# First attention of a two-layer program on one Trainium2 core: two heads per step in the upper and lower rows of TensorE

## The chip, the cores and the metric

The program runs on one core of a Trainium2 chip. Its time is device microseconds from start to end of one execution. Engines are called PE (TensorE matmuls), PEld (its weight loads), ACT (ScalarE), DVE (VectorE), POOL (GpSimd) and SP (the queue that issues DMAs). PSUM has eight banks; a 128x512 fp32 tile fills one.

## What is computed

The input x is 4 sequences of 2048 tokens with 256 features. Layer 0 adds to x a gated recurrence and an attention with routed heads; layer 1 adds a causal attention with 16 small heads and a channel mix. The change is in the attention of layer 0 alone:

```python
top_vals, top_idx = jax.lax.top_k(dist, K)              # K = 4 of 16 heads, for each of the 4 sequences
Qk = take(Q, idx) * g;  Kk = take(Kt, idx) * g;  Vk = take(V, idx) * g     # head width dh = 64
scores = jnp.einsum('bksd,bktd->bkst', Qk, Kk) / jnp.sqrt(jnp.float32(dh))
attn = jax.nn.softmax(scores, axis=-1)                  # over all 2048 keys, no mask
out = jnp.einsum('bkst,bktd->bksd', attn, Vk)
```

That is 4 x 4 = 16 units (sequence, head), each with 2048 queries, 2048 keys and width 64.

## The kernel before, in words

The stages run one after the other: `recurrence`, `route`, `project0`, `attend0`, `between`, `attend1`, `close`. `project0` writes queries and keys of every unit to memory as a high and a low part (`qk_hi`, `qk_lo`), so that fp32r matmuls of high x high, high x low and low x high give nearly fp32 scores.

`attend0` (line 600) handles one unit at a time in blocks of 512 queries: 16 x 4 = 64 blocks. Each engine runs its own program of these blocks, written out by hand in `body`, eight blocks to a turn of a hardware loop; semaphores alone tie the engines together. In a block, x counts 16 tiles of 128 keys. For each x:

- **Scores** (line 736): the three products are 192 rows of contraction. They are packed in two matmuls of 96 and 97 rows (`qa`/`ka`, `qb`/`kb`); the 97th row adds minus the maximum of each query. Output `score_ps[x % 3]`, keys on partitions, queries on columns.
- **exp** (line 778): ACT reads the bank and writes `probs[x % 8]`.
- **Maxima** (line 703): one matmul for the block two later (`far`), queries on partitions, into one of three banks `chunk_ps`; DVE reduces it to a maximum (line 819). After 16 of these, a transpose (line 747) turns the maxima into a row, DVE copies it, SP moves it by DMA to the 97th row.
- **Weighted sums** (line 711): `pv_ps[half] += v[x].T @ probs[x]` in fp32, even x in columns 0 to 63 of the array, odd x in 64 to 127. They are issued in batches of 2, 4, 4 and 6 at x = 4, 8, 12 and 15. An fp32 matmul shows as two records.
- **Sums of exp**: POOL adds 11 of the 16 tiles (line 801), DVE 5 (line 832), and DVE adds both (line 839).
- **Fold** (lines 722 and 723), for the block before (`prev`), at x = 4 to 7: a matmul with the matrix `fold` turns `u` (the copy of `pv_ps`, line 782) and adds its two halves, another turns the sums. DVE scales and writes `out` (line 848).

PSUM: three score banks, three maxima banks, `pv_ps`, `fold_ps`.

## Time and profile before

| | |
|---|---|
| runs | 4264.47, 4293.97, 4295.19 us (median 4293.97) |
| span of the profiled execution | 4287.0 us, mean granted TensorE clock 0.955 |
| busy: PE, PEld | 3941.9 us, 1989.4 us |
| busy: DVE, ACT, POOL | 3158.5, 2368.2, 1390.9 us |
| `attend0`, first maximum to last fold | 411.8 to 1822.2 us |

The profiled execution's time is shown as its span alone; the median of the runs is 7.0 us above it. A matmul's record includes the time that its data take through the array, so records overlap and the distance of starts says more than the mean duration. The time of one execution is the sum of its stages, so what a change in `attend0` is worth is read from that stage.

### The profile page before, as it was taken

Reading aid. Unit: us, or ns where it says so; the run is one execution under the profiler, and the core shown is the slowest. Engines: PE = TensorE matmul, PEld = TensorE weight load, DVE = VectorE, ACT = ScalarE, POOL = GpSimd, SP = SyncE. Lnnn points to the kernel's source line nnn. Section 1 sums busy time; section 2 is a strip of 40 time slices with the busy share of each in tenths; the row PEclk is TensorE's granted clock in tenths of the full one; section 3 lists DMA queues with packets and bytes.
Section 4 is the critical chain, followed back from the end, with each engine's and each line's share of the span. In section 5 each row is a group of like instructions: output and inputs, shape, how many; then the busy total and the mean of one; then the engine's idle time right before and its main releaser. Section 6 shows DMA issues by size and latency. Waiting matters only on the chain. (4 is left out here: it accounts for less than half of the span.)

```text
span 4287.0 us, 81390 instructions
## 1 busy us (share of the span) xinstructions
PE 3941.9 (92%) x20496; PEld 1989.4 (46%) x20496; DVE 3158.5 (74%) x6537; ACT 2368.2 (55%) x4299; POOL 1390.9 (32%) x1837
## 2 busy tenths in 40 slices
PE   7576999999999999979996999999999999999998
PEld 3265555555555555557774233333333333333326
DVE  7655787777777777647775888887878787887851
ACT  7632555555555555523331466666667676676672
POOL 1100556565666656634442111111111111111110
PEclk9887999999999999989997799999999999999999
DMA  4366211122111311045545223323322122223207
GB/s 143 104 225 233 71 41 42 42 66 52 42 42 43 75 42 41 7 140 172 169 160 128 43 45 45 45 46 45 46 37 39 32 42 40 46 46 47 46 6 239
DMA packets 304725, 323.14 MB, mean 75 GB/s; under 512 B 135162, under 2 KB 253050, under 8 KB 296058
## 3 DMA queue, kind: packets, MB, share of 16 engines
q1 hardware_dynamic: 304250, 317.57, 30.3%
q8 instruction: 206, 3.38, 0.4%
q14 instruction: 269, 2.20, 0.2%
HBM read 182.89 MB, written 125.83 MB: 72 GB/s over the span
## 5 line engine op out<-in xcount | busy, mean ns | idle before, releaser
L1483 ACT ACTIVATE attend_probs<-attend_score_ps 128x512 f32<-128x512 f32 (+3 forms) x2560 | 1203.4, 541 | 653.9 <-PE attend_score_ps L1438 645.1
L1527 DVE TENSOR_REDUCE attend_part<-attend_chunk_ps 128x1 f32<-128x512 f32 x1536 | 991.2, 682 | 88.4 <-PE attend_chunk_ps L1409 84.7
L778 ACT ACTIVATE attend_probs<-attend_score_ps,attend_scale_u 128x512 f32<-128x512 f32 x1024 | 700.9, 688 | 539.6 <-PE attend_score_ps L736 497.6
L1409 PE MATMUL attend_chunk_ps<-attend_ks,attend_qs 96*128 96x512 bf16 (+3 forms) x2560 | 915.8, 365 | 76.5 <-DMA attend_v<-v 36.4
L1438 PE MATMUL attend_score_ps<-attend_qs,attend_ks 97*128 97x512 bf16 (+3 forms) x2560 | 892.5, 356 | 46.5 <-issue 22.7
L819 DVE TENSOR_REDUCE attend_part<-attend_chunk_ps 128x1 f32<-128x512 f32 x1024 | 675.1, 683 | 296.5 <-PE attend_chunk_ps L703 296.1
L801 POOL TENSOR_TENSOR attend_sum_p<-attend_sum_p,attend_probs 128x512 f32<-128x512 f32 x576 | 761.5, 1322 | 311.6 <-ACT attend_probs L778 272.5
L1511 POOL TENSOR_SCALAR_AFFINE_SELECT attend_probs<-attend_probs 128x128 f32<-128x128 f32 x1024 | 295.7, 292 | 1591.7 <-ACT attend_probs L1483 1569.7
L1532 DVE CUSTOM_DVE_ANT_0 attend_masked_out<-attend_chunk_ps,program_upper 128x128 f32<-128x128 f32 (+3 forms) x1024 | 490.6, 486 | 233.2 <-PE attend_chunk_ps L1409 217.3
L1409 PEld LDWEIGHTS attend_chunk_ps<-attend_ks,attend_qs 96*128 96x128 bf16 x2560 | 249.9, 98 | 856.5 <-DVE attend_part L1527 409.1
L1421 PE MATMUL attend_pv_ps<-attend_probs,attend_v 128*32 128x512 f32 (+3 forms) x5120 | 610.7, 549 | 0.5 <-POOL attend_probs L1511 0.5
L711 PE MATMUL attend_pv_ps<-attend_probs,attend_v 128*64 128x512 f32 x2048 | 495.9, 605 | 0.0
L736 PE MATMUL attend_score_ps<-attend_qa,attend_ka 96*128 96x512 f32 x1024 | 452.9, 442 | 9.0 <-issue 8.8
L703 PE MATMUL attend_chunk_ps<-attend_ka,attend_qa 96*128 96x512 f32 x1024 | 418.9, 414 | 26.9 <-DMA attend_v<-v 24.5
L736 PE MATMUL attend_score_ps<-attend_qb,attend_kb 97*128 97x512 f32 x1024 | 407.9, 398 | 0.0
L1438 PEld LDWEIGHTS attend_score_ps<-attend_qs,attend_ks 97*128 97x128 bf16 x2560 | 251.1, 99 | 219.0 <-ACT attend_probs L1483 60.2
L736 PEld LDWEIGHTS attend_score_ps<-attend_qa,attend_ka 96*128 96x128 f32 x1024 | 195.7, 191 | 199.9 <-issue 167.0
L703 PEld LDWEIGHTS attend_chunk_ps<-attend_ka,attend_qa 96*128 96x128 f32 x1024 | 198.9, 195 | 100.5 <-DVE attend_part L819 32.0
L801 POOL TENSOR_TENSOR attend_sum_p<-attend_probs 128x512 f32<-128x512 f32 x64 | 81.8, 1277 | 480.5 <-ACT attend_probs L778 302.9
L711 PEld LDWEIGHTS attend_pv_ps<-attend_probs,attend_v 128*64 128x64 f32 x2048 | 124.2, 136 | 232.2 <-issue 175.1
L832 DVE TENSOR_TENSOR attend_sum_v<-attend_sum_v,attend_probs 128x512 f32<-128x512 f32 x192 | 208.8, 1088 | 14.2 <-ACT attend_probs L778 10.0
L736 PEld LDWEIGHTS attend_score_ps<-attend_qb,attend_kb 97*128 97x128 f32 x1024 | 194.9, 190 | 23.1
(200 smaller groups left out, 4101.0 us busy)
## 6 DMA issues: line engine op xcount, KB each, us to landing
parts<-between_parts SPq DMA_DIRECT2D x96, 256.0 KB, 2.5
attend_qs<-parts SPq DMA_DIRECT2D x96, 256.0 KB, 8.2
attend_ks<-parts SPq DMA_DIRECT2D x96, 256.0 KB, 18.1
qk_hi<-project_hi SPq DMA_DIRECT2D x32, 512.0 KB, 4.2
qk_lo<-project_lo SPq DMA_DIRECT2D x32, 512.0 KB, 5.4
o<-attend_out SPq DMA_DIRECT2D x128, 128.0 KB, 2.0
v<-between_vs SPq DMA_DIRECT2D x64, 256.0 KB, 3.6
attend_v<-v SPq DMA_DIRECT2D x16, 1024.0 KB, 23.9
```

The costliest lines, as they stand in the source:

```text
L703: e.matmul(chunk_ps[:, x % CBANKS], qa[:, s.side, s.q * BLOCK + j * P:s.q * BLOCK + (j + 1) * P], ka[:, s.side, kc * BLOCK:(kc + 1) * BLOC ...
L711: e.matmul(pv_ps[half, :], v[:, s.side, x], probs[:, x % RING], start=(x < 2), stop=(x >= KT - 2))\
L736: mm = e.matmul(score_ps[:, x % BANKS], k_[:, cur.side, x * P:(x + 1) * P], q_[:, cur.side, cur.q * BLOCK:(cur.q + 1) * BLOCK], start=(hal ...
L778: e.activation(probs[:, x % RING], score_ps[:, x % BANKS], ACT.Exp, scale=scale_u[:, s.side:s.side + 1]).then_inc(exp_done, 1)
L801: e.tensor_tensor(sum_p[:], a, probs[:, x % RING], ALU.add).then_inc(added_p, 1)
L819: e.tensor_reduce(part[:, x // QB, x % QB:x % QB + 1], chunk_ps[:, x % CBANKS], AX.X, ALU.max).then_inc(chunk_read, 1)
L1409: e.matmul(chunk_ps[:, n % CBANKS, 0:width], qs[0:R, s.slot, h, tile:tile + P], ks[0:R, s.slot, h, kc * BLOCK:kc * BLOCK + width], start=T ...
L1421: mm = e.matmul(pv_ps[h * HV:(h + 1) * HV, off:], v[:, s.slot, kt, h * HV:(h + 1) * HV], probs[:, (g * G1 + h) % RING, off:], start=(kt == ...
L1438: e.matmul(score_ps[:, x % BANKS, off:], ks[:, cur.slot, h, kt * P:(kt + 1) * P], qs[:, cur.slot, h, q * BLOCK + off:(q + 1) * BLOCK], sta ...
L1483: e.activation(probs[:, x % RING, off:], score_ps[:, x % BANKS, off:], ACT.Exp, scale=DH1 ** -0.5).then_inc(exp_done, 1)
L1527: e.tensor_reduce(part[:, h, j, 1 + kc:2 + kc], src, AX.X, ALU.max).then_inc(chunk_read, 1)
L1532: e.tensor_tensor_reduce(masked_out[:, n % 2, 0:width], src[:, 0:width], upper[:, BLOCK - width:], 1.0, LOWEST, ALU.add, ALU.max, part[:, ...
```

## The change

`attend0` now takes two heads of one sequence as a pair: 8 pairs, 32 blocks. Head 0 of the pair lies in partitions 0 to 63 and head 1 in 64 to 127 of `q_hi`, `q_lo`, `k_hi`, `k_lo`. Per key tile, each head gets four matmuls of 64 rows (three products and one that adds the maximum), issued head 0, head 1, head 0, head 1. `score_ps` keeps three banks, now one for each head and tile in turn. The maxima of both heads go to two neighbouring banks that DVE reduces in one instruction, in a ring of two such items (`item_ps`), which the transpose of the maxima and that of the result share. The weighted sum of head 0 goes to columns 0 to 63, that of head 1 to 64 to 127, in four batches of four tiles at x = 5, 9, 13 and, for the last four, x = 1 of the next block. `pv_ps` then needs no fold: four plain transposes, after eight one-column matmuls of the sums. POOL adds 12 of 16 tiles, DVE 4. Loads per pair: five DMAs instead of nine per unit. `constants` no longer makes `fold`.

```diff
+    W = 2
+    HALF = P // W
+    units = B * K0 // W
...
-    BANKS, CBANKS = 3, 3
...
+    RING, BANKS = 8, 3
...
+    by_vector = [x for x in range(KT) if x % 4 == 3]
+    by_pool = [x for x in range(KT) if x % 4 != 3]
+    NV, NP = W * (len(by_vector) - 1), W * (len(by_pool) - 1)
+    VALUES_AT = {1: (-1, 12, 16), 5: (0, 0, 4), 9: (0, 4, 8), 13: (0, 8, 12)}
+    PEAK_AT, FINISH_AT = 1, 5
...
+        q_hi, q_lo, k_hi, k_lo = (sb(n, [P, 2, T], F32R) for n in ("q_hi", "q_lo", "k_hi", "k_lo"))
+        v = sb("v", [P, 2, KT, W * DH0])
...
-        chunk_ps = pb("chunk_ps", [P, CBANKS, BLOCK])
-        pv_ps, fold_ps = (pb(n, [P, BLOCK]) for n in ("pv_ps", "fold_ps"))
-        row_ps = fold_ps[0:S, BLOCK - P:]
...
+        score_ps, item_ps = pb("score_ps", [P, BANKS, BLOCK]), pb("item_ps", [P, 2, W, BLOCK])
+        pv_ps = pb("pv_ps", [P, BLOCK])
...
+        LOADS = 5
         block = ctx.enter_context(nc.Block())
...
+                for dst, src in ((q_hi, h[0]), (k_hi, h[1]), (q_lo, l[0]), (k_lo, l[1])):
+                    e.dma_start(dst[:, i].bitcast(F32), src).then_inc(unit_in[i], 16)
+                e.dma_start(v[:, i], at_step(at_step(v0_v, s.b // (K0 // W)), s.b % (K0 // W))).then_inc(unit_in[i], 16)
...
+            e.wait_ge(consts, 4)
...
+        def bank_before(x):
+            return x - BANKS if x >= BANKS else max(y for y in range(N) if y % BANKS == x) - N
...
+            def score(s, x):
+                for n, (k_, q_) in enumerate(((k_hi, q_hi), (k_hi, q_lo), (k_lo, q_hi), (unit_row, minus))):
+                    for w in range(W):
+                        y = x * W + w
+                        rows = slice(w * HALF, (w + 1) * HALF)
+                        if n == 0 and w == 0:
+                            wait(e, exp_done, s.t * N + max(bank_before(x * W + i) for i in range(W)) + 1)
+                        if n == 3 and w == 0 and x == 0:
+                            e.wait_ge(row_in[s.slot], (s.turn + 1) * 16 * W)
+                        lhs = k_[rows] if k_ is unit_row else k_[rows, s.side, x * P:(x + 1) * P]
+                        rhs = q_[rows, s.slot] if q_ is minus else q_[rows, s.side, s.q * BLOCK:(s.q + 1) * BLOCK]
+                        mm = e.matmul(score_ps[:, y % BANKS], lhs, rhs, start=(n == 0), stop=(n == 3))
+                        if n == 3:
+                            mm.then_inc(scores_ready, 1)
+            def chunk(s, x, number, slot):
                 j, kc = x // QB, x % QB
                 if x == 0:
                     e.wait_ge(unit_in[s.side], (s.uses + 1) * 16 * LOADS)
-                wait(e, chunk_read, s.t * KT + chunk_before[x] + 1)
-                e.matmul(chunk_ps[:, x % CBANKS], qa[:, s.side, s.q * BLOCK + j * P:s.q * BLOCK + (j + 1) * P],
-                         ka[:, s.side, kc * BLOCK:(kc + 1) * BLOCK], start=True, stop=True).then_inc(chunk_ready, 1)
+                wait(e, item_read, number - 1)
+                for w in range(W):
+                    rows = slice(w * HALF, (w + 1) * HALF)
+                    mm = e.matmul(item_ps[:, slot, w], q_hi[rows, s.side, s.q * BLOCK + j * P:s.q * BLOCK + (j + 1) * P],
+                                  k_hi[rows, s.side, kc * BLOCK:(kc + 1) * BLOCK], start=True, stop=True)
...
             def pv(s, x):
                 if x == 0:
                     wait(e, u_ready, s.t)
-                e.wait_ge(exp_done, s.t * KT + x + 1)
-                half = slice(x % 2 * DH0, x % 2 * DH0 + DH0)
-                e.matmul(pv_ps[half, :], v[:, s.side, x], probs[:, x % RING], start=(x < 2), stop=(x >= KT - 2))\
-                    .then_inc(pv_done, 1)
...
+            def finish(s, number, slot):
+                e.wait_ge(u_ready, s.t + 1)
+                e.wait_ge(summed, (s.t + 1) * W)
+                wait(e, item_read, number - 1)
+                for w in range(W):
+                    for j in range(S):
+                        e.matmul(item_ps[:, slot, 1, w * S + j:w * S + j + 1], sums[:, w, j * P:(j + 1) * P], ones[:],
+                                 start=True, stop=True)
+                for j in range(S):
+                    mm = e.transpose(item_ps[:, slot, 0, j * P:(j + 1) * P], u[:, j * P:(j + 1) * P], ident)
+                mm.then_inc(item_ready, 1)
...
+                        score(cur, x)
+                    items = list(items_at(at, x))
+                    for kind, number, slot in items:
+                        if kind == "chunk":
+                            chunk(far, x, number, slot)
+                    if x in VALUES_AT:
+                        d, lo, hi = VALUES_AT[x]
+                        if at(d) is not None:
+                            for y in range(lo, hi):
+                                pv(at(d), y)
+                    for kind, number, slot in items:
+                        if kind == "peak":
+                            turn_peak(mid, number, slot)
+                        if kind == "finish":
+                            finish(prev, number, slot)
             pipelined(e, n_blocks, 2 * QB, body, ahead=2)
...
+                        s = cur
+                        wait(e, pv_done, s.t * KT + x - RING + 1)
+                        old, back = (s.t, x - RING) if x >= RING else (s.t - 1, x - RING + KT)
+                        tiles, sem_, n = (by_vector, added_v, NV) if back in by_vector else (by_pool, added_p, NP)
+                        for w in range(W):
+                            wait(e, sem_, old * n + (max(tiles.index(back), 1) - 1) * W + w + 1)
+                            e.wait_ge(scores_ready, s.t * N + x * W + w + 1)
+                            e.activation(probs[:, x % RING, w], score_ps[:, (x * W + w) % BANKS], ACT.Exp,
+                                         scale=scale_u[:, s.side, w:w + 1]).then_inc(exp_done, 1)
+                    if prev is not None and x == 1:
+                        e.wait_ge(pv_done, (prev.t + 1) * KT)
+                        if not (isinstance(prev.t, int) and prev.t == 0):
+                            e.wait_ge(item_ready, finish_number(prev.t - 1) + 1)
+                        e.activation(u[:], pv_ps[:], ACT.Copy).then_inc(u_ready, 1)
...
-                e.tensor_reduce(part[:, x // QB, x % QB:x % QB + 1], chunk_ps[:, x % CBANKS], AX.X, ALU.max).then_inc(chunk_read, 1)
+                e.tensor_reduce(part[:, :, x // QB, x % QB], item_ps[:, slot], AX.X, ALU.max).then_inc(item_read, 1)
...
+                for w in range(W):
+                    e.tensor_tensor(sums[:, w], sum_v[:, s.slot, w], sum_p[:, s.slot, w], ALU.add).then_inc(summed, 1)
...
+                    for kind, number, slot in items_at(at, x):
+                        if kind == "chunk":
+                            read(far, x, number, slot)
+                        if kind == "peak":
+                            e.wait_ge(item_ready, number + 1)
+                            wait(e, row_in[mid.slot], mid.turn * 16 * W)
+                            e.tensor_copy(row[:, mid.slot], item_ps[0:W * S, slot, 0, 0:P]).then_inc(item_read, 1)
+                        if kind == "finish":
+                            normalise(prev, number, slot)
+                    if cur is not None and x - 2 in by_vector:
+                        add(cur, x - 2)
                     if prev is not None and x == 1:
+                        add(prev, KT - 1)
+                    if prev is not None and x == 3:
                         total(prev)
```

PE's order. Before, in a block: `chunk` matmuls are the maxima, `fold_ps` the fold. The first rows are x = 3 to 5, with the batch of two weighted sums at x = 4.

```order
L703 MATMUL attend_chunk_ps<-attend_ka,attend_qa 128x512 [waits attend0_chunk_read]
L736 MATMUL attend_score_ps<-attend_qa,attend_ka 128x512 [waits attend0_exp_done]
L736 MATMUL attend_score_ps<-attend_qb,attend_kb 128x512
L703 MATMUL attend_chunk_ps<-attend_ka,attend_qa 128x512 [waits attend0_chunk_read]
L711 MATMUL attend_pv_ps<-attend_probs,attend_v 64x512 [waits attend0_exp_done,attend0_u_ready]
L711 MATMUL attend_pv_ps<-attend_probs,attend_v 64x512 [waits attend0_exp_done]
L722 MATMUL attend_fold_ps<-program_fold,attend_u 128x64 [waits attend0_out_ready,attend0_row_ready,attend0_summed,attend0_u_ready]
L723 MATMUL attend_fold_ps<-attend_ones,attend_sums 128x1
L736 MATMUL attend_score_ps<-attend_qa,attend_ka 128x512 [waits attend0_exp_done]
```

The same place now, PE at x = 5 and 6 (8 weighted sums stand where "..." is):

```order
L741 MATMUL attend_score_ps<-attend_minus,attend_unit_row 128x512 x2
L752 MATMUL attend_item_ps<-attend_k_hi,attend_q_hi 128x512 [waits attend0_item_read]
L752 MATMUL attend_item_ps<-attend_k_hi,attend_q_hi 128x512
L766 MATMUL attend_pv_ps<-attend_probs,attend_v 64x512 [waits attend0_exp_done,attend0_u_ready]
L766 MATMUL attend_pv_ps<-attend_probs,attend_v 64x512
...
L777 MATMUL attend_item_ps<-attend_ones,attend_sums 128x1 [waits attend0_item_read,attend0_summed,attend0_u_ready]
L777 MATMUL attend_item_ps<-attend_ones,attend_sums 128x1 x7
L780 MATMUL attend_item_ps<-program_ident,attend_u 128x128 x4
L741 MATMUL attend_score_ps<-attend_q_hi,attend_k_hi 128x512 [waits attend0_exp_done]
```

Two plus two matmuls of fold have become one group of eight and four, once per pair, and the weighted sums come in eights. At the tiles without a batch, PE's rows are these (x = 6 and 7):

```order
L741 MATMUL attend_score_ps<-attend_q_hi,attend_k_hi 128x512 [waits attend0_exp_done]
L741 MATMUL attend_score_ps<-attend_q_hi,attend_k_hi 128x512
L741 MATMUL attend_score_ps<-attend_q_lo,attend_k_hi 128x512 x2
L741 MATMUL attend_score_ps<-attend_q_hi,attend_k_lo 128x512 x2
L741 MATMUL attend_score_ps<-attend_minus,attend_unit_row 128x512 x2
L752 MATMUL attend_item_ps<-attend_k_hi,attend_q_hi 128x512 [waits attend0_item_read]
L752 MATMUL attend_item_ps<-attend_k_hi,attend_q_hi 128x512
L741 MATMUL attend_score_ps<-attend_q_hi,attend_k_hi 128x512 [waits attend0_exp_done]
```

Between two groups of scores only the two maxima matmuls are left. The value that the first score matmul waits for is the exp of the tile before, head 0: with three banks y % 3 for y = 2x + w, the banks of y = 2x and 2x + 1 were last used by y = 2x - 3 and 2x - 2.

## Rows read from the trace of the kernel before

**Rows 1.** Page, part 1: busy us of each engine and its instructions.

```profile
PE 3941.9 (92%) x20496; PEld 1989.4 (46%) x20496; DVE 3158.5 (74%) x6537; ACT 2368.2 (55%) x4299; POOL 1390.9 (32%) x1837
```

**Rows 2.** Windows: length, busy (count) of each engine, PEclk, DMA share, GB/s.

```profile
80.00:100.00 20.00, 15.68 (x45) 7.82 (x44) 17.20 (x34) 15.19 (x25) 2.91 (x2) 0.91 0.38 132
340.00:360.00 20.00, 12.49 (x61) 10.50 (x60) 9.44 (x15) 7.68 (x12) 0.00 (x0) 0.74 0.73 261
...
430.00:1820.00 1390.00, 1378.63 (x6163) 796.98 (x6162) 1065.18 (x1663) 739.13 (x1088) 843.29 (x640) 0.99 0.19 47
```

**Rows 3.** Timeline of PE, one block: start us, us, instruction.

```profile
1000.29 0.27 PE L747 MATMUL attend_fold_ps<-program_ident,attend_peak 128*4 128x128 f32 x1
...
1007.13 0.33 PE L722 MATMUL attend_fold_ps<-program_fold,attend_u 128*128 128x64 f32 x2
1007.30 0.33 PE L723 MATMUL attend_fold_ps<-attend_ones,attend_sums 128*128 128x1 f32 x2
1007.50 0.47 PE L736 MATMUL attend_score_ps<-attend_qa,attend_ka 96*128 96x512 f32 x1
1007.81 0.40 PE L736 MATMUL attend_score_ps<-attend_qb,attend_kb 97*128 97x512 f32 x1
1008.04 0.39 PE L703 MATMUL attend_chunk_ps<-attend_ka,attend_qa 96*128 96x512 f32 x1
1008.36 1.94 PE L711 MATMUL attend_pv_ps<-attend_probs,attend_v 128*64 128x512 f32 x8
...
1021.92 0.27 PE L747 MATMUL attend_fold_ps<-program_ident,attend_peak 128*4 128x128 f32 x1
```

**Rows 4.** Timeline of PEld, the same batch of weighted sums and after.

```profile
1008.84 0.14 PEld L711 LDWEIGHTS attend_pv_ps<-attend_probs,attend_v 128*64 128x64 f32 x2 [0.29 <-issue]
1009.27 0.14 PEld L711 LDWEIGHTS attend_pv_ps<-attend_probs,attend_v 128*64 128x64 f32 x2 [0.29 <-issue]
1010.23 0.19 PEld L736 LDWEIGHTS attend_score_ps<-attend_qa,attend_ka 96*128 96x128 f32 x1 [0.81 <-issue]
1010.34 0.19 PEld L736 LDWEIGHTS attend_score_ps<-attend_qb,attend_kb 97*128 97x128 f32 x1
```

**Rows 5.** Timeline late in the stage, a block without maxima matmuls: PE meets exp.

```profile
1801.35 0.40 PE L736 MATMUL attend_score_ps<-attend_qb,attend_kb 97*128 97x512 f32 x1
...
1801.79 3.00 ACT L778 ACTIVATE attend_probs<-attend_score_ps,attend_scale_u 128x512 f32<-128x512 f32 x5
...
1802.53 0.19 PEld L736 LDWEIGHTS attend_score_ps<-attend_qa,attend_ka 96*128 96x128 f32 x1 [0.27 <-ACT attend_probs L778]
1802.53 0.50 PE L736 MATMUL attend_score_ps<-attend_qa,attend_ka 96*128 96x512 f32 x1
```

**Rows 6.** Groups by line, 700 to 1100 us: count, busy us, mean ns, idle before.

```profile
L778 ACT ACTIVATE attend_probs<-attend_score_ps,attend_scale_u 128x512 f32<-128x512 f32 x294 | 201.7, 688 | 144.5 <-PE attend_score_ps L736 128.8 <-POOL attend_sum_p L801 9.5
L819 DVE TENSOR_REDUCE attend_part<-attend_chunk_ps 128x1 f32<-128x512 f32 x291 | 192.1, 683 | 87.1 <-PE attend_chunk_ps L703 87.0
L832 DVE TENSOR_TENSOR attend_sum_v<-attend_sum_v,attend_probs 128x512 f32<-128x512 f32 x54 | 53.3, 988 | 1.6
L801 POOL TENSOR_TENSOR attend_sum_p<-attend_sum_p,attend_probs 128x512 f32<-128x512 f32 x166 | 221.2, 1333 | 94.4 <-ACT attend_probs L778 84.8
```

**Rows 7.** Timeline of DVE around the start of the stage.

```profile
387.38 1.22 DVE L594 TENSOR_TENSOR project_vs<-project_v_ps,project_bias_v 128x1024 f32<-128x1024 f32 x1 [1.37 <-PE project_v_ps L474]
...
412.69 9.66 DVE L819 TENSOR_REDUCE attend_part<-attend_chunk_ps 128x1 f32<-128x512 f32 x16 [13.73 <-PE attend_chunk_ps L703]
```

**Rows 8.** Timeline of the first load of the stage, and of PE after it.

```profile
394.41 1.28 SPq L664 DMA_DIRECT2D attend_ka<-qk_hi  x2
...
411.81 9.60 PE L703 MATMUL attend_chunk_ps<-attend_ka,attend_qa 96*128 96x512 f32 x16 [24.47 <-DMA attend_v<-v]
```

More of the change, by code:

```diff
@@ L753, in body @@
-                if far is not None:
-                    for _ in range(rest):
-                        chunk(far, c)
-                        c += 1
-                if cur is not None:
-                    pv(cur, KT - 2)
-                    pv(cur, KT - 1)
+                        score(cur, x)
[3 more added lines that the diff above has]
+                            chunk(far, x, number, slot)
@@ L837, in total @@
                 e.wait_ge(added_v, (s.t + 1) * NV)
-                wait(e, folded, (s.t - 1) * S)
-                e.tensor_tensor(sums[:, s.slot], sum_v[:], sum_p[:], ALU.add).then_inc(summed, 1)
-            def normalise(s):
-                e.wait_ge(folded, (s.t + 1) * S)
-                e.reciprocal(inv[:], fold_ps[:, S * DH0:S * DH0 + S]).then_inc(inverted, 1)
+                if not (isinstance(s.t, int) and s.t == 0):
+                    e.wait_ge(item_ready, finish_number(s.t - 1) + 1)
@@ L870, in body @@
+                    if cur is not None and x - 2 in by_vector:
+                        add(cur, x - 2)
                     if prev is not None and x == 1:
+                        add(prev, KT - 1)
+                    if prev is not None and x == 3:
                         total(prev)
-                    if prev is not None and x == 9:
-                        normalise(prev)
                 if far is not None:
-                    for _ in range(rest):
-                        read(far, c)
-                        c += 1
@@ L878, in body @@
-                    e.wait_ge(chunk_read, (far.t + 1) * KT)
-                    wait(e, peak_turned, far.t)
-                    e.tensor_reduce(peak[:], part[:], AX.X, ALU.max, negate=True).then_inc(peaked, 1)
-                if cur is not None:
-                    for x in (KT - 3, KT - 2, KT - 1):
-                        if x in by_vector:
-                            add(cur, x)
+                    e.wait_ge(item_read, first_item(body_of(at)) + len(present(body_of(at)) if isinstance(body_of(at), int) else ALL))
```

262 lines of the change are left out of this document (120 added, 142 removed).

## The prediction

> **What bounds the kernel now.** I read the engines' totals first [rows 1]: PE is busy 92% of the span, the others far less. Totals mix stages, so the windows came next [rows 2]: from 430 to 1820 us, nearly all of `attend0`, PE is busy 1378.6 of 1390 us with the clock at 0.99, DVE 1065, POOL 843, ACT 739. PE sets the pace there, and a block lasts as long as its matmuls. The timeline of PE gives the block: the transpose of the maxima starts at 1000.29 and again at 1021.92, so 21.63 us per block and head, 43.26 us for two heads [rows 3]. Inside, the reader is to look at distances of starts: a 96- or 97-row matmul of 512 columns takes a slot of 0.23 us (1007.81 to 1008.04), though its record says 0.40.
>
> A second limit shows late in the stage, where the maxima matmuls have run out [rows 5]. A score matmul starts at 1801.35; its exp starts at 1801.79 (0.44 later), takes 0.69 [rows 6]; the weight load that waits for it starts at 1802.53 (0.05 after its end), and the matmul behind that load is 0.50 long instead of 0.40, so its data start 0.10 late. From the start of a tile's last score matmul to the first data into the bank that its exp frees: 0.44 + 0.69 + 0.05 + 0.10 = 1.28 us. With three banks and one bank per tile this loop spans three tiles and costs PE nothing while maxima matmuls fill in.
>
> **The change, part by part** (per pair of heads and 512 queries, to set against 43.26 us; there are 32).
>
> *Slots.* Before, three matmuls per head and tile: six slots for two heads. Now five pairs: four of scores, one of maxima. If the two halves of the rows run at the same time, a pair costs one slot. The nearest row is a batch of weighted sums, whose two halves of the columns do: eight records, each about 0.6 us long, take 1.94 us [rows 3], two by two every 0.43 (weight loads at 1008.84 and 1009.27 [rows 4]). A pair needs two weight loads; loads follow each other 0.11 us apart (1010.23, 1010.34 [rows 4]), so two take 0.22 and fit in 0.23. I take 0.233 for a pair; the ends are 0.22 and two slots, 0.466.
> The Trainium skill (TensorE: Matmul & The Clock Gate, Part 3) says the same of row halves, that matmuls in different row groups run at once, starts about 4 ns apart; by that 80 pairs cost 0.3 us more, 10 us in all. No row of this trace shows a row half.
>
> *The wait for exp.* A tile now fills two of the three banks, so its scores must wait for the exp of the tile just before, head 0 (the order rows show it). PE has one pair of maxima, 0.23 us, to put into the 1.28 us loop. The last pair of scores starts three slots after the first, so a tile lasts 3 x 0.233 + 1.28 = 1.98 us, where its slots alone need 5 x 0.233 = 1.17. The stall is 0.81 us. Eleven tiles without a batch behind them go so: 21.8 us. Tile 0 of a block needs both exps of tile 15 (banks 30 and 31 of the ring), so tile 15 lasts one exp spacing more, (3.00 - 0.69)/4 = 0.58 [rows 5]: 2.6 us.
>
> *Batches of weighted sums.* The work is the same: 16 tiles of two heads side by side. Before, a batch of four tiles has four pairs of records and costs, from the end of the maxima slot (1008.04 + 0.23) to the first data of the next score (1010.23 + 0.10), 2.06 us: 4 x 0.43 and 0.34 for changing from row to column form and back. Now eight pairs: 3.44 + 0.34 = 3.78. The exps finish below it, so no stall. Four such tiles: 4 x (1.17 + 3.78) = 19.8 us.
> The Trainium skill (TensorEngine Tiling (Array Packing), Key Properties) says that changing the tiling mode drains TensorE; the trace agrees with 0.34 per visit, and the rule speaks against the change because the finish and the transpose of the maxima now use the full array between row halves. By it the sum is higher, by the estimate in the range below.
>
> *Fold.* Four records of fold and sums take 0.37 us, and the next score starts 0.08 late [rows 3], 0.11 per record, the spacing of weight loads. Before, 32 records per pair of heads; now 16 for the sums and four transposes: 20 x 0.11 = 2.2 us, and the transpose of the maxima 0.1.
>
> Sum: 21.8 + 2.6 + 19.8 + 2.3 = 46.5 us against 43.26: 3.2 x 32 = **+103 us**.
>
> *Cover for the rest.* DVE reads two banks at once; the nearest row is a two-bank addition from PSUM, 1.22 us [rows 7], against 2 x 0.68 [rows 6]. Then 16 reads are 19.5 us, six additions of 0.99 [rows 6] 6, totals and output about 4: 30 of 46.5 us. POOL has 22 additions of 1.33 [rows 6], 29 us. ACT has 32 exps of 0.58 spacing. DVE now stands still at x = 1 and x = 5 until PE has done a batch and then the transpose or the finish; behind it wait the reads of two items, and PE needs the first only two tiles (4 us) later. If this cover fails, a tile waits 1.2 us, twice per pair: 77 us at most.
>
> *Ends.* The first load was 3,584 KB and took 394.41 to 411.81, 17.4 us [rows 8]; a pair is 5,120 KB, 24.9: +7.5. SP now waits for four constants of DVE first: some 1.5 us. The first two blocks are maxima only, bound by DVE: 16 reads in 9.66 us [rows 7]; now 16 x (1.22 - 0.08) = 18.2: +17. The last two blocks saved the maxima before, and save little now: +2. Together **+28 us**.
>
> Less POOL work in the constants I cost at nothing. The layout of `v` and `out` moves longer runs by DMA, which is hidden behind the blocks.
>
> 103 + 28 = 131. The profiled span of 4287.0 becomes 4418; with the 7.0 us between span and median, **4425 us**.
>
> **The rivals.**
> - *The stall is not there (faster).* Place: the wait of the first score matmul at the tiles without a batch. The pair would take 80 x 0.233 + 4 x 3.78 + 2.3 = 36.1 us, 7.2 less than before, so 4294 - 229 + 28 = 4093. It decides below a loop of 0.93 us instead of 1.28: then the stall is 0.46, and 12 x 0.35 = 4.2 us per pair pay for the rest. For it: the change removes a sixth of the slots. Against: exp alone is 0.69 and the way to it 0.44. I give 0.08, and 0.07 to a case half way, 4250 to 4340.
> - *The row halves take turns.* A pair is two slots: head 0's last score starts six slots in, a tile lasts 6 x 0.233 + 1.28 = 2.68, twelve of them 32.7; batch tiles 4 x (2.33 + 3.78) = 24.4; 2.3: 59.4 us, +517, so 4839. Against: column halves do not. 0.08.
> - *Weight loads of the halves do not overlap each other.* A load is 0.19 long [rows 4]; two in a row make 0.38 per pair. A tile is 3 x 0.38 + 1.28 = 2.42, twelve 29.6; batch tiles 4 x (1.9 + 3.78) = 22.7; 2.3: 54.6, +363, so 4685. 0.07.
> - *The clock falls.* In stages with idle PE the clock is lower: 15.68 of 20 us busy at 0.91, 12.49 at 0.74 [rows 2]. With 12 stalls of 0.81 us, of which the records cover 0.27, PE is busy about 85% of a pair, in stalls under a microsecond. At 0.91 in the whole stage a fifth of the time is at the lower level, 1.2 GHz, and loses half its work: about 110 us, 4535. 0.04.
>
> **The numbers.** The forecast has 0.66 and its own range is 4350 (pairs at 0.22, no cost for changing form: 23 + 43 us less) to 4490 (half a visit of 0.34 more at the finish and at the maxima, 11 us, and most of the failed cover). The range reaches down into the half-way case and up to the weight-load case, so that a fifth is left out: 4300 to 4690. One per cent, 43 us, is what a measurement can tell: faster than 4251 has 0.08, within 0.08, slower 0.84.
>
> **What would show it.** Slots: in a tile, eight score records in pairs a few ns apart, pairs every 0.23 us. Stall: the load of the first score matmul after 12 of 16 tiles is released by ACT, tile to tile 1.98, and PE idle before it near 0.5 us; wrong if DVE or POOL is named there instead. Batches: 16 records in 3.5 us and no wait behind them. Period: the transposes of the maxima 46.5 us apart. Clock: about 0.99 from 440 to 1900. The forecast fails if the loop is well under 1.28 us, if pairs of matmuls are not one slot, or if the two-bank maximum takes much over 1.2 us.

## The result, and the profile after

| | before | after |
|---|---|---|
| median of the runs | 4294.58 us (4264.47 to 4296.3, 4 runs) | 4462.93 us (4443.69 to 4464.51, 4 runs) |
| ratio | | 1.0407, 95% interval 1.0367 to 1.0446 |
| span of the profiled execution | 4287.0 us, clock 0.955 | 4462.0 us, clock 0.941 |

The kernel is 168 us slower; the forecast said 131 and a range of 4300 to 4690. The first line of the page answers to [rows 1]: every engine but POOL is busy for less time, PE too, and the span is longer.

```profile
PE 3882.1 (87%) x22128; PEld 1864.4 (42%) x22128; DVE 2999.5 (67%) x5820; ACT 2297.8 (51%) x4267; POOL 1472.5 (33%) x1898
```

The windows (length, busy and count of PE, PEld, DVE, ACT, POOL, then the clock) answer to the last of [rows 2]. There PE was busy 1378.6 of 1390 us. Now 221 of 1440 us are idle and the clock is 0.96.

```profile
460.00:1900.00 1440.00, 1219.22 (x7287) 627.77 (x7285) 863.03 (x901) 620.91 (x983) 865.43 (x658) 0.96 0.08 28
```

The waits of the same window (who waits, for whom, us in total, times, longest) name one cause, the exps:

```profile
PEld attend_score_ps L741 <- ACT attend_probs L820: 380.8, 356, 1.6
...
PE attend_score_ps L741 <- ACT attend_probs L820: 218.2, 356, 1.2
```

PE's timeline of two tiles and a batch answers to [rows 3]. A row with x2 holds the records of both heads.

```profile
1002.45 0.49 PE L741 MATMUL attend_score_ps<-attend_q_hi,attend_k_hi 64*128 64x512 f32 x2 [0.54 <-ACT attend_probs L820]
1002.79 0.39 PE L741 MATMUL attend_score_ps<-attend_q_lo,attend_k_hi 64*128 64x512 f32 x2
1003.02 0.39 PE L741 MATMUL attend_score_ps<-attend_q_hi,attend_k_lo 64*128 64x512 f32 x2
1003.25 0.39 PE L741 MATMUL attend_score_ps<-attend_minus,attend_unit_row 64*128 64x512 f32 x2
1003.48 0.40 PE L752 MATMUL attend_item_ps<-attend_k_hi,attend_q_hi 64*128 64x512 f32 x2
1004.41 0.49 PE L741 MATMUL attend_score_ps<-attend_q_hi,attend_k_hi 64*128 64x512 f32 x2 [0.54 <-ACT attend_probs L820]
...
1005.76 3.65 PE L766 MATMUL attend_pv_ps<-attend_probs,attend_v 128*64 128x512 f32 x16
1009.35 0.50 PE L741 MATMUL attend_score_ps<-attend_q_hi,attend_k_hi 64*128 64x512 f32 x2
```

Pairs are 0.23 us apart, a tile without a batch is 1.96, one with a batch 4.94 (1004.41 to 1009.35), and the stall is released by ACT. A period, from one transpose of the maxima to the next, is 46.47 to 46.49 us at its shortest (938.66 to 985.14, 1032.73 to 1079.22). That is the forecast 46.5. But the mean of the 30 periods is 48.29, and the experiments look for these 1.8 us first, then for what makes the stall.

The distances of the maxima's starts, read along such a timeline for a period at full clock, are the table to which all experiments come back (`b` a batch of weighted sums ahead, `p` also the transpose, `f` also the finish):

| kernel | distances, us | period in the hardware loop |
|---|---|---|
| after | f7.31, 1.96 x3, b4.94, 1.97, 1.96 x2, b4.94, 1.97, 2.56, 1.97, p5.14, 1.97, 1.96 x2 | 46.47 |
| head 1 one product behind | f7.56, 1.51, 1.50, 1.52, b5.17, 1.50, 1.52, 1.51, b5.17, 1.51, 2.81, 1.51, p5.38, 1.88, 1.51 x2 | 43.09 |
| two behind | f7.42, 1.53, 1.51 x2, b5.05, 1.50, 1.53, 1.50, b5.05, 1.52, 3.01, 1.28, p5.38, 1.88, 1.28, 1.61 | 42.57 |
| three behind | f7.33, 1.75, 1.74, 1.75, b4.94, 1.75, 1.74, 1.74, b4.94, 1.75, 3.26, 1.26, p5.14, 1.89, 1.61, 1.74 | 44.35 |
| four banks | f7.43, 1.37, 1.17, 1.38, b4.94, 1.16, 1.39, 1.16, b5.06, 1.15, 1.39, 1.15, p5.60, 1.15, 1.41, 1.17, then 2.77 | 40.8 |

### The profile page after: what moved, and what is told of

Its sections match the earlier page's. It is cut to its first block and busy times, and to the rows that moved or that the text cites. A ratio compares the mean times of both kernels' runs of the same rounds, so it can differ in the third digit from the quotient of the medians.

```text
span 4462.0 us, 79474 instructions
## 1 busy us (share of the span) xinstructions
PE 3882.1 (87%) x22128; PEld 1864.4 (42%) x22128; DVE 2999.5 (67%) x5820; ACT 2297.8 (51%) x4267; POOL 1472.5 (33%) x1898
## 2 busy tenths in 40 slices
DMA packets 267700, 306.02 MB, mean 69 GB/s; under 512 B 67450, under 2 KB 218106, under 8 KB 261114
## 5 line engine op out<-in xcount | busy, mean ns | idle before, releaser
L1576 DVE TENSOR_REDUCE attend_part<-attend_chunk_ps 128x1 f32<-128x512 f32 x1536 | 991.8, 682 | 87.7 <-PE attend_chunk_ps L1458 84.6
L846 POOL TENSOR_TENSOR attend_sum_p<-attend_sum_p,attend_probs 128x512 f32<-128x512 f32 x640 | 844.9, 1349 | 472.0 <-ACT attend_probs L820 472.0
L1487 PE MATMUL attend_score_ps<-attend_qs,attend_ks 97*128 97x512 bf16 (+3 forms) x2560 | 895.6, 357 | 42.3 <-DMA attend_qs<-attend_row 16.7
L869 DVE TENSOR_REDUCE attend_part<-attend_item_ps 128x2 f32<-128x1024 f32 x512 | 624.3, 1224 | 362.4 <-PE attend_item_ps L752 362.3
L741 PE MATMUL attend_score_ps<-attend_q_hi,attend_k_hi 64*128 64x512 f32 x1024 | 266.6, 517 | 242.5 <-ACT attend_probs L820 240.0
L741 PEld LDWEIGHTS attend_score_ps<-attend_q_hi,attend_k_hi 64*128 64x128 f32 x1024 | 99.4, 191 | 481.0 <-ACT attend_probs L820 415.6
L752 PE MATMUL attend_item_ps<-attend_k_hi,attend_q_hi 64*128 64x512 f32 x1024 | 223.7, 432 | 35.9 <-DMA attend_v<-v 24.6
L741 PE MATMUL attend_score_ps<-attend_q_hi,attend_k_lo 64*128 64x512 f32 x1024 | 213.1, 412 | 0.0
L741 PE MATMUL attend_score_ps<-attend_minus,attend_unit_row 64*128 64x512 f32 x1024 | 213.1, 411 | 0.0
L741 PE MATMUL attend_score_ps<-attend_q_lo,attend_k_hi 64*128 64x512 f32 x1024 | 212.4, 411 | 0.0
L1470 PEld LDWEIGHTS attend_pv_ps<-attend_probs,attend_v 128*32 128x32 f32 x5120 | 102.0, 109 | 206.1 <-ACT attend_probs L1532 112.5
```

The lines of the kernel that those rows point to most:

```text
L741: mm = e.matmul(score_ps[:, y % BANKS], lhs, rhs, start=(n == 0), stop=(n == 3))
L846: e.tensor_tensor(sum_p[:, s.slot, w], a, probs[:, x % RING, w], ALU.add).then_inc(added_p, 1)
L869: e.tensor_reduce(part[:, :, x // QB, x % QB], item_ps[:, slot], AX.X, ALU.max).then_inc(item_read, 1)
L1470: mm = e.matmul(pv_ps[h * HV:(h + 1) * HV, off:], v[:, s.slot, kt, h * HV:(h + 1) * HV], probs[:, (g * G1 + h) % RING, off:], start=(kt == ...
L1487: e.matmul(score_ps[:, x % BANKS, off:], ks[:, cur.slot, h, kt * P:(kt + 1) * P], qs[:, cur.slot, h, q * BLOCK + off:(q + 1) * BLOCK], sta ...
L1576: e.tensor_reduce(part[:, h, j, 1 + kc:2 + kc], src, AX.X, ALU.max).then_inc(chunk_read, 1)
```

## The experiments

Each kernel is the changed one but for the edit shown. Ratios are to the kernel before, with their 95% intervals.

### The idle, filled with matmuls

The pair of maxima is issued three times at tiles without a batch, five times at tile 15; the repeats write the same values.

```diff
-                for w in range(W):
+                for w in [i % W for i in range(W * (1 + again))]:
...
+                            chunk(far, x, number, slot, 0 if cur is None or x in VALUES_AT else 4 if x == KT - 1 else 2)
```

> Extra work into the stall: at the eleven ordinary tiles without a batch the pair of maxima matmuls is issued three times instead of once (same operands, same banks, only the last one signals), at tile 15 five times. Theory A (PE waits there for exp, and the stalls also let the clock fall, which costs the 1.8 us by which a mean period of 48.3 exceeds the shortest of 46.5): the 0.47 us per tile fit into the 0.81 us stall, the period stays at 46.5, PE is busier and the clock of the stage goes from 0.95 to about 0.99, so the time falls by some 30 x 1.8 = 54 us, to about 4409. Theory B (the stall is as in A, but the excess has another cause, such as waits for POOL or DVE): 4463. Theory C (PE is limited by its slots, no slack behind the exp wait): 26 more slots of 0.233 x 32 = 194 us more, 4657.

Measured: 4442.57 us, 1.036 (1.0329 to 1.0391). Windows of the changed kernel, then of this one:

```profile
460.00:1700.00 1240.00, 1050.82 (x6311) 541.16 (x6309) 745.17 (x781) 537.54 (x851) 751.27 (x570) 0.97 0.09 32
```

```profile
460.00:1700.00 1240.00, 1201.92 (x7758) 670.60 (x7756) 761.30 (x794) 544.24 (x862) 761.87 (x576) 0.99 0.09 32
```

Twenty-six more slots of work in a period (two each at eleven tiles, four at tile 15) leave its shortest length at 46.55 us: the loop through exp sets it, and PE's slots are free there. The clock rises from 0.97 to 0.99, so the idle costs clock. The median is 20 us lower where 54 were expected, and the intervals of the two ratios overlap; that there is a gain rests on the traces, in which the last transpose of the maxima comes at 1873.59 instead of 1901.54 us. The expectation had put all of the excess down to the idle. Part of it is the order of waits of the next experiment, and part is a kind of half-clock stretch that the filling does not end.

In the changed kernel the stretches at half clock begin at two places of the period only, 14 and 12 of them in the stage. One is right behind the finish, 14 us after the transpose; the other follows the longest idle, of tile 15 to tile 0, and is gone with the filling (the first kind still comes, 11 times):

```profile
1024.68 0.51 PE L741 MATMUL attend_score_ps<-attend_q_hi,attend_k_hi 64*128 64x512 f32 x2 [1.12 <-ACT attend_probs L820]
1025.02 0.60 PE L741 MATMUL attend_score_ps<-attend_q_lo,attend_k_hi 64*128 64x512 f32 x2
1025.41 0.63 PE L741 MATMUL attend_score_ps<-attend_q_hi,attend_k_lo 64*128 64x512 f32 x2
1025.84 0.63 PE L741 MATMUL attend_score_ps<-attend_minus,attend_unit_row 64*128 64x512 f32 x2
```

Pairs of the changed kernel here are 0.43 apart, the level of 1.2 GHz. The five periods of the hardware loop without such a stretch are 46.47 to 46.60 us long, those with one 47.5 to 48.0, so 1.0 to 1.6 more; periods with more of it reach 51.4. They account for some 40 us of the stage: 30 periods by 1.8 over the forecast are 54, less the 14 of the next experiment.

### The order of ACT's waits

Outside the hardware loop (the first eight periods and the last five) the shortest periods were 47.54 us, not 46.47, at full clock. There exp starts 0.51 us after the last pair of scores; in the loop 0.42 (1003.25 to 1003.67). Rows of PE and ACT:

```profile
512.49 0.39 PE L741 MATMUL attend_score_ps<-attend_minus,attend_unit_row 64*128 64x512 f32 x2
```

```profile
513.00 1.27 ACT L820 ACTIVATE attend_probs<-attend_score_ps,attend_scale_u 128x512 f32<-128x512 f32 x2 [6.05 <-PE attend_score_ps L741]
...
1003.67 1.26 ACT L820 ACTIVATE attend_probs<-attend_score_ps,attend_scale_u 128x512 f32<-128x512 f32 x2 [0.70 <-PE attend_score_ps L741]
```

An exp has up to three waits. In the loop the one for the scores, the last to come, stands on the exp itself. Outside it the compiled program puts the first wait of the source on the exp and the others into an instruction ahead of it, the one for the scores among them. The edit writes that one first.

```diff
-                        wait(e, pv_done, s.t * KT + x - RING + 1)
...
+                            if isinstance(s.t, int):
+                                e.wait_ge(scores_ready, s.t * N + x * W + w + 1)
+                            if w == 0:
+                                wait(e, pv_done, s.t * KT + x - RING + 1)
```

> The change as it is, but in the blocks that stand outside the hardware loop the exp's wait for the scores is written ahead of its two other waits. In the trace of the change, periods outside the loop are 47.5 us and inside it 46.5, both at the full clock; outside, ACT's exp stands behind a separate wait instruction and starts 0.51 us after the last score matmul instead of 0.43. Theory (which wait the exp itself carries makes 0.09 us per tile): the periods outside the loop become 46.5, some 15 of them, so about 16 us less: 4447. Rival (the loop itself makes the difference, or the clock): periods outside stay at 47.5, 4463.

Measured: 4437.29 us, 1.0374 (1.0322 to 1.0425).

```profile
501.75 0.51 PE L741 MATMUL attend_score_ps<-attend_q_hi,attend_k_hi 64*128 64x512 f32 x2 [0.54 <-ACT attend_probs L824]
...
503.71 0.49 PE L741 MATMUL attend_score_ps<-attend_q_hi,attend_k_hi 64*128 64x512 f32 x2 [0.54 <-ACT attend_probs L824]
```

The tiles outside the loop are 1.96 apart, exp starts 0.43 behind the scores (500.58 to 501.01), and two periods there are 46.52 and 46.55: the 0.09 us of the wait is real, 13 periods of 1.05, or 14 us. The run gained 26, but the intervals of the two kernels overlap, so the size rests on the tiles, not on the total.

### One head behind the other

Head 1's products are issued one, two or three places behind head 0's, so that its exp is not the last thing in the loop. Its tile ends later than head 0's.

```diff
+            def score(cur, prev, x):
+                for n in range(4):
+                    if cur is not None:
+                        product(cur, x, 0, n)
+                    if n >= LAG:
+                        if cur is not None:
+                            product(cur, x, 1, n - LAG)
+                    elif x > 0:
+                        if cur is not None:
+                            product(cur, x - 1, 1, n - LAG + 4)
```

> Head 1 runs one matmul behind head 0 (head 0's product n goes beside head 1's product n-1) and each head waits for its own bank. Nothing else changes. Theory A (the loop from a tile's last score matmul over exp to the bank it frees, 1.28 us, sets the tile): head 0 is complete two slots after the wait instead of three, a tile without a batch goes from 1.98 to 0.47 + 1.28 = 1.75, so 0.23 x 12 x 32 = 90 us less, 4373, and down to 4320 if the clock falls less often too. Theory B (the tile is set by something else than this loop, e.g. DVE's two-bank maximum of 1.22 or the loads): 4463, no change.

> As the run in which head 1 is one matmul behind, but three behind. Theory A: the exp of head 0 and that of head 1 have their loops half a tile apart. Head 0's last product starts at the same time as head 1's first, so a tile cannot be shorter than 1.28, and over two tiles 2T >= 1.28 + 6 slots = 2.68, T = 1.34 instead of 1.98: 12 x 0.64 = 7.7 us per period, 246 us, and 54 for the clock: about 4165. Rival (the loop is not the cause): no change, 4463; rival (PE's in-order issue makes head 0 wait behind head 1's bank): no better than the run one behind, about 4373.

> Head 1 two matmuls behind head 0. The two runs before (one behind: shortest period 43.1; three behind: tiles of 1.75) showed that I had counted the run three behind wrongly: head 0's bank comes from head 1 of the tile before the last, whose last product lies in slot s-1 of the next tile, so a tile is the longer of 1.28 + (3-s) slots and 1.28 + (s-1) slots: 1.75 for s = 1 and for s = 3, and 1.51 for s = 2. Theory A (this loop sets the tile): tiles of 1.51, period 43.1 - 12 x 0.23 = 40.3, about 90 us below the run one behind: 4243. Rival (something else, such as the order of the two heads' loads after a wait, made the run three behind slow): tiles of 1.75 here too or longer, 4333 or more.

Measured: one behind 4332.76 us, 1.0109 (1.0075 to 1.0144); three 4379.6, 1.0206 (1.0176 to 1.0237); two 4302.12, 1.0045 (1.0025 to 1.0066). One behind is 130 us faster than the changed kernel without one matmul less, which shows that the stall is the loop's and not the slots'.

The expectation for three was wrong: it counted only the path through head 0's exp. The one for two had both paths, and its tile of 1.51 came; but by the same count one behind should have had 1.75, and has 1.51. Its rows tell why. PE:

```profile
1003.30 0.49 PE L742 MATMUL attend_score_ps<-attend_q_hi,attend_k_hi 64*128 64x512 f32 x1
...
1003.64 0.39 PE L742 MATMUL attend_score_ps<-attend_minus,attend_unit_row 64*128 64x512 f32 x1
...
1004.81 0.50 PE L742 MATMUL attend_score_ps<-attend_q_hi,attend_k_hi 64*128 64x512 f32 x1
```

Head 1's first product waits for an exp (1003.30); head 0's third starts with it, and its fourth (1003.64) only 0.33 behind, not two slots. The exp of that fourth frees head 1's next bank 1.17 later. So a tile is 1.17 + 0.10 + k x 0.233, k being the slots from the waiting product to the last one of the other head: k = 3 in lockstep, 1, 1 and 2 for one, two and three behind, or 1.97, 1.50, 1.50, 1.74. The table has 1.96, 1.51, 1.51, 1.75. This count was made after the runs.

Two behind reached its 1.51 and still missed its total by 59 us (period 42.57, not 40.3). The table shows where: 3.01 at the change of block, 1.88 after the transpose, and batches of 5.05. Rows at the change of block:

```profile
1001.39 0.50 PE L742 MATMUL attend_score_ps<-attend_q_hi,attend_k_hi 64*128 64x512 f32 x1
...
1003.49 0.49 PE L742 MATMUL attend_score_ps<-attend_q_hi,attend_k_hi 64*128 64x512 f32 x1 [0.56 <-ACT attend_probs L833]
...
1005.00 0.49 PE L742 MATMUL attend_score_ps<-attend_q_hi,attend_k_hi 64*128 64x512 f32 x1 [0.56 <-ACT attend_probs L833]
```

A block writes 32 banks' worth into a ring of three. Two are left over, so at tile 0 (1003.49) each head waits for an exp one later than elsewhere: 3.01 and 1.28 where two tiles of 1.51 would stand, 1.3 us lost.

### Weighted sums behind every tile

```diff
-    VALUES_AT = {1: (-1, 12, 16), 5: (0, 0, 4), 9: (0, 4, 8), 13: (0, 8, 12)}
+    VALUES_AT = {x: (-1, x + 14, x + 15) if x < 2 else (0, x - 2, x - 1) for x in range(KT)}
```

> The weighted sums are not issued in four batches of four tiles but one tile (two heads) behind every tile, two tiles late. Theory A: every tile then has 1.17 us of slots + 0.86 of weighted sums + 0.34 for changing between row and column form = 2.37, more than the loop of 1.98, so no stall: 16 x 2.37 + 2.3 = 40.2 us a period, 6.3 less than 46.5, 201 us, and 54 for the clock: about 4208. Rival (each change of form costs more than in the batches of before, or the wait for the copy of the sums takes the place of the stall): at 0.72 instead of 0.34 a visit the gain is gone but for the clock, 4400 or more.

Measured: 4224.85 us, 0.9842 (0.9809 to 0.9875): one line turns the change into a gain.

```profile
1000.25 0.50 PE L741 MATMUL attend_score_ps<-attend_q_hi,attend_k_hi 64*128 64x512 f32 x2
...
1001.28 0.40 PE L752 MATMUL attend_item_ps<-attend_k_hi,attend_q_hi 64*128 64x512 f32 x2
1001.61 1.08 PE L766 MATMUL attend_pv_ps<-attend_probs,attend_v 128*64 128x512 f32 x4
1002.62 0.50 PE L741 MATMUL attend_score_ps<-attend_q_hi,attend_k_hi 64*128 64x512 f32 x2
```

Tiles are 2.37 apart and no idle is left. The 1.01 us of weighted sums stand in the loop, where the stall was, so exp is hidden 16 times and not 4. The price is the change between row and column form: 5 slots and 4 slots are 9 x 0.233 = 2.10, so a visit costs 0.27, twelve more of them 3.2 us a period.

### Four banks for the scores

Three banks were the cause of the stall, so this one has four; the maxima keep three single banks, each reduced and released alone.

```diff
-    RING, BANKS = 8, 3
+    RING, BANKS = 8, 4
...
-                yield kind, number, slot
+                yield kind, number, (2 * first % 3, (2 * first + 1) % 3)
```

> The change with four score banks instead of three and three banks for maxima, transposes and results instead of four, each head's maxima read by itself as before the change; heads in lockstep as in the change. Theory A (the stall is the third bank's: scores must wait for the exp of the tile just before): now they wait for the exps of the tile before the last, two tiles cannot be shorter than 3 slots + 1.28 + 0.58 = 2.56, so 1.28 a tile instead of 1.98: 12 x 0.70 = 8.4 per period and one exp spacing, 9 x 32 = 288, and some 40 for the clock: about 4135, below the kernel before. Rival (three banks of maxima make PE wait for DVE instead): tiles above 1.5 with DVE named as releaser, 4240 or more.

> Four score banks and head 1 two matmuls behind. Theory A: both loops are now shorter than the five slots of a tile, 1.17 us, so PE never waits for exp: at most 0.11 x 12 x 32 = 42 us below the run with four banks alone, about 4095. Rival (with four banks DVE's maxima, 2 x 0.60 us per tile, or the changes of form set the pace): no change against the run with four banks alone.

Measured: 4249.97 us, 0.9923 (0.9903 to 0.9944), and with head 1 two behind as well 4231.96, 0.9875 (0.9829 to 0.992). The stall on ACT is gone: tiles of 1.16 to 1.39. Both fell short of their totals by over 100 us, and most of it is DVE that came in its place: from 460 to 1660 us PE waits for it 66.9 us in the first and 63.3 in the second. PE, then DVE:

```profile
1002.56 0.39 PE L752 MATMUL attend_item_ps<-attend_k_hi,attend_q_hi 64*128 64x512 f32 x1
1005.34 0.50 PE L752 MATMUL attend_item_ps<-attend_k_hi,attend_q_hi 64*128 64x512 f32 x1 [2.38 <-DVE attend_part L873]
```

```profile
999.45 2.48 DVE L873 TENSOR_REDUCE attend_part<-attend_item_ps 128x1 f32<-128x512 f32 x4
1001.85 2.84 DVE L896 TENSOR_TENSOR attend_sums<-attend_sum_v,attend_sum_p 128x512 f32<-128x512 f32 x2
1004.60 1.87 DVE L873 TENSOR_REDUCE attend_part<-attend_item_ps 128x1 f32<-128x512 f32 x3
```

At 1.17 us a tile DVE's two reductions (1.24) are already slower than PE, and any addition ahead of them fills the three item banks.

### Four banks, batches of two, and DVE's additions parted

First the weighted sums of two tiles behind every second tile; then, on top, DVE's two additions of a tile one behind each of two tiles.

```diff
+    VALUES_AT = {x: (-1, 14, 16) if x == 1 else (0, x - 3, x - 1) for x in range(1, KT, 2)}
...
-                    if cur is not None and x - 2 in by_vector:
-                        add(cur, x - 2)
+                    for w in range(W):
+                        if cur is not None and x - 2 - w in by_vector:
+                            add(cur, x - 2 - w, [w])
```

> Four score banks and three item banks as in the run before, and the weighted sums of two tiles behind every second tile instead of four behind every fourth. Theory: with the idle gone, what is left of a period is slots, switches to and from the weighted sums, and the pile-ups on DVE that cost 1.6 us at a tile (2.77 between two maxima where 1.17 is all slots) in the run with batches of four. A tile is 1.17 to 1.39, say 1.25; 16 x 1.25 + 8 x (8 x 0.233 + 0.2) + 2.3 = 38.8, to 40.4 with a pile-up left. Against 40.62 in the run with one tile behind each (4224.85 us) that is up to 1.8 less per period: 4170 to 4215, taken 4185. Rival (DVE is the bound now, however the work is spread): no less than the 4250 of four banks with batches of four.

> The kernel of four score banks, three item banks and weighted sums of two tiles behind every second tile (4231.33 us, period 40.7 to 41.0 where the slots make 38.8), with DVE's two additions of a tile (2.99 us in one piece ahead of the next four maxima) put one behind each of two tiles. Theory (PE waits at the third item bank because the two additions stand ahead of the maxima): the stalls of 0.82 twice and 0.48 once a period go, about 2 us of a period, 31 x 1.8 = 56: 4175, 4160 to 4200. Rival (DVE's total per period, 73% busy, or its reads that start when both banks are full, set it): 4231 within 15.

Measured: 4231.33 us, 0.9886 (0.9859 to 0.9914), well above its expectation, and then 4185.32 us, 0.9774 (0.9754 to 0.9794), inside it. DVE before and after the second edit:

```profile
1003.83 2.48 DVE L873 TENSOR_REDUCE attend_part<-attend_item_ps 128x1 f32<-128x512 f32 x4 [2.07 <-PE attend_item_ps L752]
1006.23 2.99 DVE L887 TENSOR_TENSOR attend_sum_v<-attend_probs 128x512 f32<-128x512 f32 x2
1009.14 2.47 DVE L873 TENSOR_REDUCE attend_part<-attend_item_ps 128x1 f32<-128x512 f32 x4
```

```profile
1006.29 0.97 DVE L887 TENSOR_TENSOR attend_sum_v<-attend_sum_v,attend_probs 128x512 f32<-128x512 f32 x1
1007.32 1.29 DVE L873 TENSOR_REDUCE attend_part<-attend_item_ps 128x1 f32<-128x512 f32 x2
1008.52 1.26 DVE L887 TENSOR_TENSOR attend_sum_v<-attend_sum_v,attend_probs 128x512 f32<-128x512 f32 x1
```

DVE idled 2.07 us and then held PE up: not its total but its order was the limit. With the additions parted PE is busy 1238.3 of 1240 us:

```profile
460.00:1700.00 1240.00, 1238.32 (x7730) 698.47 (x7728) 891.66 (x1433) 638.20 (x1047) 943.67 (x699) 0.99 0.10 33
```

This version beats both kernels: it is 2.3% faster than the one before (4285.78 us in these runs).

### The two heads' products in turn

Is the alternation of the heads needed? Here the upper rows' four products are issued first, then the lower rows' four; once in the changed kernel, once in the kernel with weighted sums behind every tile, where no idle hides anything.

```diff
-                for n, (k_, q_) in enumerate(((k_hi, q_hi), (k_hi, q_lo), (k_lo, q_hi), (unit_row, minus))):
-                    for w in range(W):
+                for w in range(W):
+                    for n, (k_, q_) in enumerate(((k_hi, q_hi), (k_hi, q_lo), (k_lo, q_hi), (unit_row, minus))):
```

> One tile's eight score products in turn: the upper rows' four, then the lower rows' four; all else as in the changed kernel. Theory (a product of 64 rows takes its full slot of 0.233 us, and only a neighbour in the other rows runs beside it): the tile is 9 slots of 0.233 = 2.10 us, the wait for the exponentials is gone since the first head's has 5 slots behind it, batch tiles 5.88, period 12 x 2.10 + 4 x 5.88 + 2.3 = 51.0 against 46.5; 31 periods of +4.5 = +140, less the 39 us of half clock that go with the idle: 4560. Rival (the halves save nothing, what one product takes is set by its columns and its neighbour's order does not matter, since the wait sets the tile): 4463 as the changed kernel.

> The kernel that has one tile's weighted sums behind every tile (4224.85 us, PE never idle in a tile of 2.37 us), with the eight score products in turn: four of the upper rows, then four of the lower. In the changed kernel this order cost nothing (4457.52 us), and the records still stood in pairs. Theory (the lower rows' products overtake and run beside the upper ones, so the order written down does not matter): 4225, within 15. Rival (they ran one after the other, and the idle wait for the exponentials hid it): here nothing hides it, the tile grows by four slots of 0.233 = 0.93 less the 0.1 or so of wait that it still had, to 3.2; 31 periods of 16 x 0.85 = +420, 4640.

Measured: 4457.52 us, 1.0417 (1.0384 to 1.045), and 4220.07 us, 0.9852 (0.9834 to 0.987): each like its twin in lockstep. The second, PE:

```profile
1002.46 0.51 PE L741 MATMUL attend_score_ps<-attend_q_hi,attend_k_hi 64*128 64x512 f32 x2
1002.79 0.40 PE L741 MATMUL attend_score_ps<-attend_q_lo,attend_k_hi 64*128 64x512 f32 x2
1003.02 0.41 PE L741 MATMUL attend_score_ps<-attend_q_hi,attend_k_lo 64*128 64x512 f32 x2
1003.26 0.41 PE L741 MATMUL attend_score_ps<-attend_minus,attend_unit_row 64*128 64x512 f32 x2
1003.49 0.41 PE L752 MATMUL attend_item_ps<-attend_k_hi,attend_q_hi 64*128 64x512 f32 x2
```

The same line and operands appear twice in each row: the lower rows' first product starts with the upper rows' first, some 0.01 us behind, though it stands four matmuls later in the program. The compiled program keeps the written order, the upper rows' four and then the lower rows' four, so it is not the compiler that pairs them. Eight products take four slots in either order. My expectation for the first of the two was wrong by 100 us.
The Trainium skill (TensorE: Matmul & The Clock Gate, Part 3, The mechanism) says that what is pulled ahead is weight loads, and that matmuls start and end in program order. By that the lower rows' four would have started one by one behind the upper rows' and the second kernel would have gone toward its rival's 4640; the trace disagrees, and the measurement decides.

## Why the prediction held, and what it sized wrongly

- **Slots:** 0.233 a pair, measured 0.23, the records of the two heads some ns apart. The two rivals of more than a slot are out.
- **The stall:** 1.98 forecast, 1.96 to 1.97 measured, 12 times a period, released by ACT. That it is the three banks is shown three ways: work put into it is free, moving head 1 shortens it, a fourth bank removes it. Tile 15: 2.6, measured 2.56.
- **Batches:** 4.95 forecast, 4.94 measured.
- **Finish and transpose:** 2.3 forecast. Measured 0.20 and 2.37 over a plain batch, 2.57. The 0.27 more is 9 us in 32 pairs, close to the 11 that stood in the forecast's own upper end for changing form there; other terms were 0.3 too high (the tiles' stall above all), so that the period came out at exactly 46.5 is luck: two small errors cancel.
- **DVE's cover:** held; the two-bank maximum is 1224 ns against 1.22 assumed:

```profile
L869 DVE TENSOR_REDUCE attend_part<-attend_item_ps 128x2 f32<-128x1024 f32 x512 | 624.3, 1224 | 362.4 <-PE attend_item_ps L752 362.3
```

- **Ends:** the first load was put at +7.5 us and is none. It takes 395.64 to 411.67, 16.0 us against 17.4 [rows 8]; more bytes, but in longer runs (67450 packets under 512 B in the whole program, 135162 before). Scaling by bytes was the mistake; that the runs' length is what helped was not tried. The two maxima-only blocks were put at +17. A block's sixteen reads take 18.19 us against 9.66 [rows 7], and the first scores come 16.7 us later, at 448.65 instead of 431.99. That term held. Rows of SP, PE and DVE of the changed kernel; the last is the first score of the kernel before:

```profile
395.64 0.35 SPq L695 DMA_DIRECT2D attend_q_hi<-qk_hi  x1
...
411.67 1.22 PE L752 MATMUL attend_item_ps<-attend_k_hi,attend_q_hi 64*128 64x512 f32 x4 [24.59 <-DMA attend_v<-v]
...
448.65 0.63 PE L741 MATMUL attend_score_ps<-attend_q_hi,attend_k_hi 64*128 64x512 f32 x2
```

```profile
412.58 18.19 DVE L869 TENSOR_REDUCE attend_part<-attend_item_ps 128x2 f32<-128x1024 f32 x16 [15.90 <-PE attend_item_ps L752]
```

```profile
431.99 0.63 PE L736 MATMUL attend_score_ps<-attend_qa,attend_ka 96*128 96x512 f32 x1
```

- **The clock:** the forecast took 0.99 for the stage, and a rival with a chance of 0.04 put all of it at 0.91. It was 0.96, between the two: some 40 us. This is the step that failed. The prediction had computed 85% busy and named the case, but carried none of it in its own sum.
- **Not foreseen:** the order of ACT's waits outside the hardware loop, 14 us. Nor the turns of that loop: PE stood still before a score with nothing to wait for 8.8 us in five turns of the kernel before (a period of 23.25 us at 778.9 where 21.63 is usual) and 2.5 us in the one turn of the changed kernel, a gain of 6 that the sum of 43.26 a pair leaves out.

The stage from the first maximum to the first matmul of `between` grew from 1426.3 us (411.81 to 1838.08) to 1605.5 (411.67 to 2017.15), by 179: 103 for the periods, 17 for the first blocks, 40 for the clock, 14 for the waits, 6 less for the turns of the loop, and some 11 left that were not parted, the last blocks among them. The rest of the program is 4 us shorter, which makes the 175 between the spans. So the forecast's 131 is near the 168 with most terms right, the clock missing, and a load that it had wrongly added.

## What to carry to other kernels

Before packing two units of work into one step, count the banks: what halves the matmuls also halves the distance in the ring, and a loop through another engine that was hidden over three tiles came to set twelve of sixteen. Where such a stall stands, first look whether work of the same engine that is done in batches can be spread over the stalls; here one line was worth 238 us, and a fourth bank 213, which passed it only once the batches were made smaller and DVE's order was mended too. And where a stage that was full gets idle in every tile, the clock needs a term in the sum itself, not only a rival.

## What the hardware showed

- Matmuls in the other half of the rows overtake: issued four matmuls later in the compiled program, they start 0.01 us behind the first and take no slots of their own (4220.07 us against 4224.85).
- A wait that is an instruction of its own ahead of an exp adds 0.09 us over one that stands on the exp (0.51 against 0.42), if it is the last to come.
- Clock stretches at 1.2 GHz began at two places of the period: behind 1.12 us of idle (in 12 of the stage's periods, not in all), and behind the finish (in 14), where PE had done 16 one-column matmuls in 1.95 us and four transposes. Filling the tiles' idle ended the first kind only. One such stretch cost 1.0 to 1.6 us.
